# Turning the row maxima's parts with float32r products in place of float32 transposes, in a two-layer graph attention kernel

## The chip, the cores and the metric

The kernel runs on one core of a Trainium2 chip. The metric is the device time of one execution in microseconds (us); lower is better. Names of engines: PE is TensorE (matmul), PEld its weight load, DVE VectorE, ACT ScalarE, POOL GpSimd, SP SyncE, which here only issues DMAs.

## The reference, cut to what matters

The inputs are x (16, 512, 256) in float32 and a 0/1 adjacency adj (16, 512, 512). Two layers follow one another, each with a residual and a layer norm:

```python
# layer 0: 8 heads of 32 dimensions
q, k, v = [(x @ W + b).reshape(bs, n, 8, 32) for W, b in ((Wq, bq), (Wk, bk), (Wv, bv))]
logits = einsum('bqhd,bkhd->bhqk', q, k) / sqrt(32)
logits = where(adj > 0, logits, -1e9)
attn   = softmax(logits, axis=-1)
out    = relu(einsum('bhqk,bkhd->bqhd', attn, v).reshape(bs, n, 256) @ Wo + bo)
x      = layernorm(x + out)
# layer 1: additive graph attention
h      = x @ W.T;  e = leaky_relu(h @ a1 + (h @ a2).T, 0.2)
attn   = softmax(where(adj == 0, -1e9, e), axis=2)
x      = layernorm(x + elu(attn @ x))
```

The softmax of layer 0 subtracts the maximum of each query's row of logits; the change is in how this maximum travels.

## The kernel before, in words

**Order of the work.** The 16 batches run through a software pipeline written out by hand. One loop over a stage number `s` stands in each engine's program, and each step in it names its batch by an offset (`s + 1`, `s`, `s - 1`, ...). An engine works strictly in the written order. Semaphores connect the engines. The eight banks of PSUM are four pairs; the pair `m_bank` goes round among all small uses in the order of `M_ORDER`.

**Logits twice.** For each head and each tile of 128 queries, `row_scores` (L850) makes the logits with the queries on the partitions, and DVE's `maximum` (L596) adds the mask and takes the maximum of each row into `maxes`. Later `scores` (L875 mask, L876 logits) makes them again with the keys on the partitions, now less the query's maximum, and ACT's `weights` (L443) exponentiates them. `weigh` (L892) multiplies by v: 32 columns of weights for each of 4 heads, which go to partitions 0, 32, 64 and 96 of the output. `denominators` (L902) has the same form.

**The maxima's way.** The second set of logits has its maximum in two extra rows of `q_st` against rows of -1 in `k_st` (98 rows in place of 96). So the maximum must be turned from one number per partition to one row. This is done for each batch in two halves `g` of 4 heads:

1. ACT's `high_max` (L452) rounds `maxes` into the first part of `m_split`, in the float32r type.
2. POOL's `low_max` (L345) writes the rest, maximum less high part, into the second part.
3. PE's `turn_max` (L859) turns four blocks of 128 partitions by 8 numbers into 8 partitions by 512 of a bank of `m_bank`.
4. ACT's `take_max` (L421) copies these into `m_parts`, and SP stores that into the two rows of `q_st`.

`turn_max(s, 0)` stands in PE's order between `row_scores(s, 17)` and `row_scores(s, 18)`, and `turn_max(s, 1)` between `row_scores(s + 1, 2)` and `scores(s, 3, 0)`.

**Number types on PE.** The logits and the projections to q, k (L818) and v (L836) multiply operands of type float32r, a rounded float32. `weigh`, `denominators`, the projection out (L918) and the graph's sum (L963) multiply plain float32. The other turns, of `f_col` (L938) and of the graph's weights (L949), are transposes in plain float32, as those of `turn_max` are. The operands of a product: the first is the stationary one (weights), the second the moving one, whose columns stream. In the turns, the data are the weights and the identity streams.

Of the kernel before, what the change touches and what calls it, by code (L numbers as in the profile page):

```python
# [5 lines left out]
ALU = mybir.AluOpType  # L6
ACT = mybir.ActivationFunctionType
AX_X = mybir.AxisListType.X
F32 = mybir.dt.float32
F32R = mybir.dt.float32r  # L10
# [8 lines left out]
P = 128  # L19
# [6 lines left out]
def build_program(nc, x, xT, adj, adjT, Wq, bq, Wk, bk, Wv, bv, Wo, bo, W1, a1, a2, out):  # L26
# [3 lines left out]
    NT = N // P  # L30
    FT = D // P
    G = FT
    HG = H // G
# [5 lines left out]
    with ExitStack() as ctx:  # L39
        def sb(name, shape, dt=F32):  # L40
            return ctx.enter_context(nc.sbuf_tensor(name, shape, dt))
# [4 lines left out]
        def sem(name):  # L46
            return ctx.enter_context(nc.semaphore(name))
# [7 lines left out]

        ident = sb("ident", [P, P])
        ident_bf = sb("ident_bf", [P, P], BF16)
        ones = sb("ones", [P, P])
        minus_half = sb("minus_half", [P, NT])
        wq_h, wq_l = sb("wq_h", [P, FT, D], F32R), sb("wq_l", [P, FT, D], F32R)  # L60
# [17 lines left out]
        mask_t = [sb(f"mask_t{i}", [P, NT, N], BF16) for i in range(2)]  # L78
        mask_g = [sb(f"mask_g{i}", [P, NT, N], BF16) for i in range(3)]
        maxes = sb("maxes", [P, NT, H])  # L80
        m_split = sb("m_split", [P, NT, 2, HG])
        m_parts = sb("m_parts", [2 * HG, N], F32R)

        bias_rows = sb("bias_rows", [P, 1, D], F32R)
# [51 lines left out]
        max_done, mh_done, msplit_done = sem("max_done"), sem("mh_done"), sem("msplit_done")  # L136
# [15 lines left out]
        def here(b):  # L152
            return 0 <= b < B

        def hold(eng, spare):
            eng.sem_inc(spare, 1)
# [148 lines left out]
        @block.gpsimd  # L305
        def _(pool):
            def split_xT(b):
                if not here(b):
                    return
                pool.wait_ge(xh_done, b + 1)  # L310
                pool.tensor_tensor(xT_l[:], xT_in[:], xT_h[:].bitcast(F32), ALU.subtract).then_inc(xl_done, 1)  # L311

            def add_keys(b, u, j):
                if not here(b):
                    return
                g, t = divmod(u, NT)
                pool.wait_ge(exp_done, b * CH + HG * u + j + 1)
                if t == 1:
                    if j == 0 and b * G + g > 0:
                        pool.wait_ge(den_ready, b * G + g)  # L320
                    pool.tensor_tensor(psums[:, j, :], probs[(u - 1) % 2][:, j, :], probs[u % 2][:, j, :],  # L321
                                       ALU.add).then_inc(add_done, 1)
                else:
                    pool.wait_ge(add_done, b * ADDS + (g * 3 + t - 2) * HG + j + 1)
                    pool.tensor_tensor(psums[:, j, :], psums[:, j, :], probs[u % 2][:, j, :],  # L325
                                       ALU.add).then_inc(add_done, 1)

            def deviation1(b):
                if not here(b):
                    return  # L330
                pool.wait_ge(mv1_done, b * NT + NT)
                hold(pool, held_pool)
                pool.tensor_scalar(ve1[:], mv1[:, :, 1], EPS, 1.0, ALU.add, ALU.mult).then_inc(ve1_done, 1)
                pool.tensor_scalar(nmean1[:], mv1[:, :, 0], -1.0, 1.0, ALU.mult, ALU.mult).then_inc(ve1_done, 1)
                pool.wait_ge(ve1_done, b * 2 + 2)
                pool.tensor_tensor(rstd1[:], ve1[:], minus_half[:], ALU.pow).then_inc(rstd1_done, 1)
                pool.wait_ge(rstd1_done, b * 2 + 1)
                pool.tensor_tensor(shift1[:], nmean1[:], rstd1[:], ALU.mult).then_inc(rstd1_done, 1)

            def low_max(b, g):  # L340

                if not here(b):
                    return
                pool.wait_ge(mh_done, b * G + g + 1)
                pool.tensor_tensor(m_split[:, :, 1, :].bitcast(F32R), maxes[:, :, g * HG:(g + 1) * HG],  # L345
                                   m_split[:, :, 0, :], ALU.subtract).then_inc(msplit_done, 1)

            def deviation2(b):
                if not here(b):
                    return  # L350
                pool.wait_ge(mv2_done, b * NT + NT)
                hold(pool, held_pool)
                pool.tensor_scalar(ve2[:], mv2[:, :, 1], EPS, 1.0, ALU.add, ALU.mult).then_inc(ve2_done, 1)
                pool.tensor_scalar(nmean2[:], mv2[:, :, 0], -1.0, 1.0, ALU.mult, ALU.mult).then_inc(ve2_done, 1)  # L354
                pool.wait_ge(ve2_done, b * 2 + 2)
                if b > 0:
                    pool.wait_ge(outn_done, b * NT)
                pool.tensor_tensor(rstd2[:], ve2[:], minus_half[:], ALU.pow).then_inc(rstd2_done, 1)  # L358
                pool.wait_ge(rstd2_done, b * 2 + 1)
                pool.tensor_tensor(shift2[:], nmean2[:], rstd2[:], ALU.mult).then_inc(rstd2_done, 1)  # L360

            pool.memset(ones[:], 1.0).then_inc(c_pool, 1)
            pool.memset(minus_half[:], -0.5).then_inc(c_pool, 1)
            pool.wait_ge(c_pool, 1)
            pool.affine_select(out=ident[:], in_=ones[:], compare_op=ALU.is_equal, fill=0.0, base=0,
                               pattern=[[-1, P]], channel_multiplier=1).then_inc(c_ident, 1)
            pool.memset(bias_rows[:].bitcast(F32), 0.0).then_inc(c_zero, 1)
            for s in range(FIRST, LAST):
                add_keys(s - 2, 6, 3); add_keys(s - 2, 7, 0); add_keys(s - 2, 7, 1); add_keys(s - 2, 7, 2)
                add_keys(s - 2, 7, 3); add_keys(s - 1, 1, 0); add_keys(s - 1, 1, 1); add_keys(s - 1, 1, 2)  # L370
                add_keys(s - 1, 1, 3); add_keys(s - 1, 2, 0); deviation2(s - 4); add_keys(s - 1, 2, 1)
                low_max(s - 1, 1); add_keys(s - 1, 2, 2); add_keys(s - 1, 2, 3); deviation1(s - 2)
                add_keys(s - 1, 3, 0); add_keys(s - 1, 3, 1); add_keys(s - 1, 3, 2); add_keys(s - 1, 3, 3)
                add_keys(s - 1, 5, 0); split_xT(s + 1); low_max(s, 0); add_keys(s - 1, 5, 1)
                add_keys(s - 1, 5, 2); add_keys(s - 1, 5, 3); add_keys(s - 1, 6, 0); add_keys(s - 1, 6, 1)
                add_keys(s - 1, 6, 2)
# [3 lines left out]
        def _(act):  # L380
# [64 lines left out]
            def high_max(b, g):  # L445

                if not here(b):
                    return
                act.wait_ge(max_done, b * CH + (g + 1) * HG * NT)
                if b * G + g > 0:  # L450
                    act.wait_ge(mT_ready, b * G + g)
                act.copy(m_split[:, :, 0, :].bitcast(F32R), maxes[:, :, g * HG:(g + 1) * HG]).then_inc(mh_done, 1)  # L452

            def normalise1(b, i):
                if not here(b):
# [83 lines left out]
        def _(dve):  # L539
# [190 lines left out]
            def split_heads(n, hi, lo, count):  # L730
                for c in range(FT):
                    dve.tensor_copy(by_head(hi[:, c, :]),
                                    from_head(g_p[:, n, c * D:(c + 1) * D])).then_inc(c_dve, 1)
                dve.wait_ge(c_dve, count)
                for c in range(FT):
                    dve.tensor_tensor(by_head(lo[:, c, :]), from_head(g_p[:, n, c * D:(c + 1) * D]),
                                      by_head(hi[:, c, :]).bitcast(F32), ALU.subtract).then_inc(c_split, 1)
# [21 lines left out]

            dve.wait_ge(c_ident, 1)  # L760
            dve.tensor_copy(ident_bf[:], ident[:])
            dve.wait_ge(d_wqk, 64)
            split_heads(0, wq_h, wq_l, FT)
            split_heads(1, wk_h, wk_l, 2 * FT)
# [31 lines left out]
        def _(pe):  # L796
            def open_bank(name, i, b):

                n = m_use[name, i, b]
                if n >= 2:  # L800
                    done, count = taken(*m_taken[n - 2])
                    pe.wait_ge(done, count)
                return m_bank[n % 2]
# [49 lines left out]
            def turn_max(b, g):  # L853
                if not here(b):
                    return
                bank = open_bank("max", g, b)
                pe.wait_ge(msplit_done, b * G + g + 1)
                for t in range(NT):
                    mm = pe.transpose(bank[0:2 * HG, t * P:(t + 1) * P],  # L859
                                      m_split[:, t, :, :].rearrange("p r j -> p (r j)"), ident[:])  # L860
                mm.then_inc(mT_ready, 1)

            def scores(b, u, j):
# [178 lines left out]
```

## Time and profile before

| what | value |
|---|---|
| median of 3 runs | 953.1 us (952.87 to 962.45) |
| the profiled execution, its own time | 952.05 us |
| its span, first to last instruction | 950.2 us |
| TensorE's granted clock, mean over the span | 0.982 |
| PE busy | 891.7 us (94%) |
| DVE busy | 843.5 us (89%) |
| POOL busy | 623.7 us (66%) |
| ACT busy | 610.1 us (64%) |
| the products of L859 | 128, 19.2 us busy |

The profiled execution took 1.85 us more than its span and 1.05 us less than the median of the runs. A busy time is the union of the instructions' spans on that engine. PE's matmuls overlap one another in the records, so a matmul's duration says less than the distance from its start to the next one's.

### The profile page before, as it was taken

What the parts mean: (1) busy time and instruction counts of PE and PEld (TensorE: products, weight loads), DVE (VectorE), ACT (ScalarE), POOL (GpSimd) and SP (SyncE); (2) the same over time, 40 slices, a digit from 0 to 9 for tenths busy, and PEclk for the clock granted to TensorE, in tenths of its full rate; (3) what the DMA queues carried; (4) which work ended last, traced back from release to release, by engine and by line L of the source; (5) the groups of instructions that cost most, each with busy time, mean ns of one, the idle gap of its engine ahead of it and who ended that gap; (6) DMA issues with size and microseconds to landing.
All of it is one profiled execution on the core that took longest, in us unless ns stands there. A gap on an engine that the chain in (4) does not pass through costs nothing. (4 is left out here: it accounts for less than half of the span.)

```text
span 950.2 us, 16639 instructions
## 1 busy us (share of the span) xinstructions
PE 891.7 (94%) x4744; PEld 563.7 (59%) x4744; DVE 843.5 (89%) x2183; ACT 610.1 (64%) x1201; POOL 623.7 (66%) x568
## 2 busy tenths in 40 slices
PE   3589999999999999999999999999999999999884
PEld 2445545666666666666666666756666665745353
DVE  5687998899999999999999999999999999988762
ACT  1135467575867677675767677676767767576754
POOL 1037858678676858688676867787685866868711
PEclk9699999999999999999999999999999999999997
DMA  6977866756556766655566775656566674611011
GB/s 149 181 145 136 156 112 112 155 89 136 103 136 121 156 135 113 138 117 121 119 133 133 138 152 103 138 117 120 120 142 135 116 171 72 139 19 46 4 42 45
DMA packets 68684, 111.97 MB, mean 118 GB/s; under 512 B 5617, under 2 KB 23282, under 8 KB 68594
## 3 DMA queue, kind: packets, MB, share of 16 engines
q1 hardware_dynamic: 68594, 110.91, 58.4%
q8 instruction: 39, 0.64, 0.3%
q14 instruction: 51, 0.42, 0.2%
HBM read 51.65 MB, written 8.39 MB: 63 GB/s over the span
## 5 line engine op out<-in xcount | busy, mean ns | idle before, releaser
L443 ACT ACTIVATE probs<-score_bank 128x512 f32<-128x512 f32 x512 | 298.0, 598 | 162.0 <-PE score_bank L876 85.6
L596 DVE CUSTOM_DVE_ANT_0 a_bank<-a_bank,mask_a 128x512 f32<-128x512 f32 x512 | 353.4, 692 | 38.6 <-PE a_bank L850 35.2
L325 POOL TENSOR_TENSOR psums<-psums,probs 128x512 f32<-128x512 f32 x256 | 341.3, 1361 | 3.5 <-ACT probs L443 3.4
L321 POOL TENSOR_TENSOR psums<-probs 128x512 f32<-128x512 f32 x128 | 188.8, 1500 | 166.0 <-PE m_bank L902 150.4
L876 PE MATMUL score_bank<-q_st,k_st 98*128 98x512 f32 x512 | 278.1, 545 | 2.1 <-ACT probs L443 2.1
L850 PE MATMUL a_bank<-k_st,q_st 96*128 96x512 f32 x512 | 225.7, 442 | 22.9 <-DVE maxes L596 11.9
L850 PEld LDWEIGHTS a_bank<-k_st,q_st 96*128 96x128 f32 x512 | 97.8, 191 | 104.7 <-DVE maxes L596 57.6
L875 PE MATMUL score_bank<-mask_t,ident_bf 128*128 128x512 bf16 x384 | 149.0, 388 | 2.9 <-ACT probs L443 2.7
L892 PE MATMUL o_bank<-probs,v 128*32 128x512 f32 x1024 | 136.9, 607 | 0.7 <-ACT probs L443 0.7
L963 PE MATMUL m_bank<-rows,g_pT 128*128 128x256 f32 x512 | 122.0, 383 | 0.3 <-ACT g_pT L493 0.3
L876 PEld LDWEIGHTS score_bank<-q_st,k_st 98*128 98x128 f32 x512 | 100.6, 196 | 31.1 <-issue 11.7
L963 PEld LDWEIGHTS m_bank<-rows,g_pT 128*128 128x128 f32 x512 | 97.9, 192 | 16.9 <-issue 1.7
L583 DVE TENSOR_TENSOR score_bank<-score_bank,mask_t 128x512 f32<-128x512 f32 x128 | 89.7, 700 | 7.0 <-PE score_bank L876 6.7
L875 PEld LDWEIGHTS score_bank<-mask_t,ident_bf 128*128 128x128 bf16 x384 | 37.2, 97 | 79.7 <-issue 58.9
L596 DVE DVE_READ_ACCUMULATOR2_ANT maxes<- 128x1 f32 x512 | 71.6, 140 | 0.0
L665 DVE CUSTOM_DVE_ANT_0 g_p<-rows,w 128x256 f32<-128x256 f32 x128 | 65.5, 527 | 4.6 <-ACT rows L460 4.6
L918 PE MATMUL m_bank<-wo,oT 128*128 128x256 f32 x256 | 65.4, 379 | 0.0
L311 POOL TENSOR_TENSOR xT_l<-xT_in,xT_h 128x1024 fp32r<-128x1024 f32 x16 | 37.9, 2369 | 39.3 <-ACT xT_h L388 39.3
L493 ACT COPY g_pT<-m_bank 128x512 f32<-128x512 f32 x64 | 38.2, 601 | 28.2 <-PE m_bank L949 28.2
L918 PEld LDWEIGHTS m_bank<-wo,oT 128*128 128x128 f32 x256 | 48.4, 189 | 8.7 <-issue 0.8
L892 PEld LDWEIGHTS o_bank<-probs,v 128*32 128x32 f32 x1024 | 21.7, 108 | 45.7 <-issue 39.8
L701 DVE SCALAR_TENSOR_TENSOR rows<-h1e,rows 128x512 f32<-128x512 f32 x32 | 33.5, 1048 | 16.2 <-ACT h1e L518 10.1
(100 smaller groups left out, 1393.4 us busy)
## 6 DMA issues: line engine op xcount, KB each, us to landing
adj_in<-in_adj SPq DMA_DIRECT2D x16, 1024.0 KB, 8.4
q_st<-q_h SPq DMA_DIRECT2D x64, 256.0 KB, 7.1
k_st<-k_h SPq DMA_DIRECT2D x64, 256.0 KB, 5.6
adj_in<-in_adjT SPq DMA_DIRECT2D x16, 1024.0 KB, 5.1
xT_in<-in_xT SPq DMA_DIRECT2D x16, 512.0 KB, 7.7
q_st<-q_l SPq DMA_DIRECT2D x32, 256.0 KB, 6.7
k_st<-k_l SPq DMA_DIRECT2D x32, 256.0 KB, 7.1
rows<-in_x SPq DMA_DIRECT2D x16, 512.0 KB, 3.9
```

The lines of the kernel that those rows point to most:

```text
L321: pool.tensor_tensor(psums[:, j, :], probs[(u - 1) % 2][:, j, :], probs[u % 2][:, j, :], ALU.add).then_inc(add_done, 1)
L325: pool.tensor_tensor(psums[:, j, :], psums[:, j, :], probs[u % 2][:, j, :], ALU.add).then_inc(add_done, 1)
L443: act.activation(probs[u % 2][:, j, :], score_bank[c % 2][:], ACT.Exp, scale=SCALE).then_inc(exp_done, 1)
L583: dve.tensor_tensor(bank, bank, mask_t[b % 2][:, t, :], ALU.add).then_inc(added_done, 1)
L596: dve.tensor_tensor_reduce(a_bank[n % 2][:], a_bank[n % 2][:], mask_a[b % 2][:, t, :], 1.0, -3.0e38, ALU.add, ALU.max, maxes[:, t, h:h + 1 ...
L665: dve.tensor_tensor_reduce(g_p[:, 0, (n % 2) * D:(n % 2 + 1) * D], rows[b % 2][:, t, :], w12[:, n % 2, :], 1.0, 0.0, ALU.mult, ALU.add, f_ ...
L850: pe.matmul(a_bank[n % 2][:], q_st[b % 2][0:3 * HD, h, t * P:(t + 1) * P], k_st[b % 2][0:3 * HD, h, :], start=True, stop=True).then_inc(sa ...
L875: pe.matmul(bank, ident_bf[:], mask_t[b % 2][:, t, :], start=True, stop=False)
L876: pe.matmul(bank, k_st[b % 2][0:KR, h, t * P:(t + 1) * P], q_st[b % 2][0:KR, h, :], start=c in ADDED, stop=True).then_inc(sb_ready, 1)
L892: mm = pe.matmul(o_bank[g][HD * j:HD * (j + 1), :], v[b % 2][:, t, h * HD:(h + 1) * HD], probs[u % 2][:, j, :], start=(t == 0), stop=(t == ...
L918: mm = pe.matmul(dst, oT[:, g, t * P:(t + 1) * P], wo[:, g, :], start=False, stop=(k == 1 and g == G - 1))
L963: mm = pe.matmul(dst, g_pT[:, t, r * P:(r + 1) * P], rows[b % 2][:, t, :], start=(t == 0), stop=(t == NT - 1))
```

## The change

`turn_max` no longer calls PE's transpose, which works in a mode of its own, on plain float32 operands. It calls an ordinary matmul with the same weights (`m_split`, 8 columns) and the same moving operand, an identity of 128 columns. Both are now declared as float32r: `m_split` is allocated in that type, and a new identity `ident_r` is copied once by DVE ahead of the loop. In the program as it is built, a call on PE with at most 32 columns of weights is given a tile of 32 of the array's columns: `weigh`, `denominators` and the transposes of `turn_max` carry one, and the new products name no other.

```diff
+        ident_r = sb("ident_r", [P, P], F32R)
...
-        m_split = sb("m_split", [P, NT, 2, HG])
+        m_split = sb("m_split", [P, NT, 2, HG], F32R)
...
-                pool.tensor_tensor(m_split[:, :, 1, :].bitcast(F32R), maxes[:, :, g * HG:(g + 1) * HG],
-                                   m_split[:, :, 0, :], ALU.subtract).then_inc(msplit_done, 1)
+                pool.tensor_tensor(m_split[:, :, 1, :], maxes[:, :, g * HG:(g + 1) * HG],
+                                   m_split[:, :, 0, :].bitcast(F32), ALU.subtract).then_inc(msplit_done, 1)
...
-                act.copy(m_split[:, :, 0, :].bitcast(F32R), maxes[:, :, g * HG:(g + 1) * HG]).then_inc(mh_done, 1)
+                act.copy(m_split[:, :, 0, :], maxes[:, :, g * HG:(g + 1) * HG]).then_inc(mh_done, 1)
...
             dve.wait_ge(c_ident, 1)
             dve.tensor_copy(ident_bf[:], ident[:])
+            dve.tensor_copy(ident_r[:], ident[:])
             dve.wait_ge(d_wqk, 64)
...
                 for t in range(NT):
-                    mm = pe.transpose(bank[0:2 * HG, t * P:(t + 1) * P],
-                                      m_split[:, t, :, :].rearrange("p r j -> p (r j)"), ident[:])
+
+                    mm = pe.matmul(bank[0:2 * HG, t * P:(t + 1) * P],
+                                   m_split[:, t, :, :].rearrange("p r j -> p (r j)"), ident_r[:],
+                                   start=True, stop=True)
                 mm.then_inc(mT_ready, 1)
```

## Rows read from the trace of the kernel before

**Rows 1.** The page: busy time by engine, and the span in 40 slices.

```profile
PE 891.7 (94%) x4744; PEld 563.7 (59%) x4744; DVE 843.5 (89%) x2183; ACT 610.1 (64%) x1201; POOL 623.7 (66%) x568
...
PE   3589999999999999999999999999999999999884
...
DVE  5687998899999999999999999999999999988762
```

**Rows 2.** Windows of one batch's length, busy time of each engine.

```profile
core 0: us, PE busy (x) PEld busy (x) DVE busy (x) ACT busy (x) POOL busy (x), PEclk, DMA share, GB/s
...
279.70:333.60 53.90, 53.90 (x295) 34.70 (x294) 51.12 (x137) 37.81 (x76) 39.21 (x36) 1.00 0.64 128
...
603.10:657.00 53.90, 53.90 (x295) 34.71 (x294) 51.14 (x137) 37.82 (x76) 39.21 (x36) 1.00 0.65 128
```

**Rows 3.** Waits from 171.9 to 819.2 us: total, times, longest.

```profile
PEld score_bank L875 <- issue: 45.3, 156, 0.8
...
PEld a_bank L850 <- DVE maxes L596: 30.2, 36, 0.8
PEld o_bank L892 <- issue: 29.8, 96, 0.4
DVE a_bank L596 <- PE a_bank L850: 20.4, 48, 0.7
...
ACT m_parts L421 <- PE m_bank L859: 7.4, 12, 0.9
```

**Rows 4.** The line L859 in the same stretch.

```profile
L859 PE MATMUL m_bank<-ident,m_split x100: 270/272/274, 172.0 to 819.0; 128*8 128x128 f32 x100
```

**Rows 5.** PE's timeline around `turn_max(s, 1)`: start us, length us.

```profile
494.92 0.58 PE L850 MATMUL a_bank<-k_st,q_st 96*128 96x512 f32 x1
495.34 0.60 PE L859 MATMUL m_bank<-ident,m_split 128*8 128x128 f32 x4
495.77 0.38 PE L875 MATMUL score_bank<-mask_t,ident_bf 128*128 128x512 bf16 x1
495.80 0.59 PE L876 MATMUL score_bank<-q_st,k_st 98*128 98x512 f32 x1
496.23 0.40 PE L850 MATMUL a_bank<-k_st,q_st 96*128 96x512 f32 x1
```

**Rows 6.** Groups by line and form: busy us, mean ns of one.

```profile
L892 PE MATMUL o_bank<-probs,v 128*32 128x512 f32 x1024 | 136.9, 607 | 0.7 <-ACT probs L443 0.7
L963 PE MATMUL m_bank<-rows,g_pT 128*128 128x256 f32 x512 | 122.0, 383 | 0.3 <-ACT g_pT L493 0.3
L949 PE MATMUL m_bank<-ident,g_p 128*128 128x128 f32 x256 | 39.0, 276 | 1.6 <-ACT g_p L484 1.2 <-DVE oT L607 0.2 <-ACT g_pT L493 0.2
```

**Rows 7.** PE's timeline: products of float32r and of plain float32, 256 columns.

```profile
451.21 0.28 PE L836 MATMUL m_bank<-wv_h,xT_h 128*128 128x256 f32 x1
451.33 0.28 PE L836 MATMUL m_bank<-wv_l,xT_h 128*128 128x256 f32 x1
451.45 0.28 PE L836 MATMUL m_bank<-wv_h,xT_l 128*128 128x256 f32 x1
...
452.50 1.89 PE L963 MATMUL m_bank<-rows,g_pT 128*128 128x256 f32 x8
```

**Rows 8.** PE's timeline around a `weigh`.

```profile
467.21 0.60 PE L859 MATMUL m_bank<-ident,m_split 128*8 128x128 f32 x4
467.57 0.48 PE L850 MATMUL a_bank<-k_st,q_st 96*128 96x512 f32 x1
467.89 0.39 PE L875 MATMUL score_bank<-mask_t,ident_bf 128*128 128x512 bf16 x1
...
468.44 1.07 PE L892 MATMUL o_bank<-probs,v 128*32 128x512 f32 x8
469.44 0.50 PE L876 MATMUL score_bank<-q_st,k_st 98*128 98x512 f32 x1
```

**Rows 9.** The weight loads of the same stretch.

```profile
466.98 0.54 PEld L859 LDWEIGHTS m_bank<-ident,m_split 128*8 128x8 f32 x4
...
469.44 0.19 PEld L876 LDWEIGHTS score_bank<-q_st,k_st 98*128 98x128 f32 x1 [0.84 <-issue]
```

**Rows 10.** PE's timeline where `denominators` is followed by `weigh`.

```profile
482.81 1.06 PE L902 MATMUL m_bank<-psums,ones 128*32 128x512 f32 x8
483.69 0.61 PE L892 MATMUL o_bank<-probs,v 128*32 128x512 f32 x4
```

**Rows 11.** DVE's timeline at the start.

```profile
1.39 0.30 DVE L761 CAST ident_bf<-ident 128x128 bf16<-128x128 f32 x1 [1.39 <-POOL ident L365]
6.76 1.89 DVE L732 CAST wq_h<-g_p 128x256 fp32r<-128x256 f32 x2 [5.07 <-DMA bk_col<-in_bk]
```

## The prediction

> **What bounds the kernel now.** I read the page first. PE is busy 94% of the span, DVE 89%; in the slices both stand at 9 from the fourth or fifth to near the end [rows 1]. So the page leaves two candidates. The windows of one batch's length tell them apart: a batch takes 53.9 us, PE is busy in all 53.90 of them, DVE in 51.1, and neighbouring batches agree to some hundredths [rows 2]. The waits from 171.9 to 819.2 us show who follows whom. PE itself has no entry. Its weight load has some, but while a weight load waits the product ahead still runs; DVE's entry is a wait for PE, 20.4 us in 48 pieces [rows 3]. In these 647 us (12 batches) PE's own queue sets the pace, and what a step costs there goes to the end in full. Of the 128 turns of L859 100 lie here, that is 25 of the 32 blocks of four [rows 4]. Of the other seven, five lie in the run-up and two in the run-down, where PE does wait for DVE and ACT; I count them at nothing.
>
> **What the block costs today.** A matmul's own length (272 ns) is no price, since products overlap. The price is the distance between starts. At the second turn of a batch the first transpose starts at 495.34 and the next other product at 495.77: 0.43 us for four [rows 5]. The same from the group's length: (0.60 - 0.272) / 3 = 0.109 us each [rows 4, 5], 0.44 for four. Entering it costs nothing extra: from L850 at 494.92 to 495.34. The weights of the first were loaded while the product before still ran: their load begins at 466.98, the product at 467.21 [rows 8, 9]. I take 0.44 us for a block.
>
> **What comes in its place.** Four products of float32r, 8 columns of weights, 128 moving columns. No row has that form, so three terms have to be set.
>
> First, the stream. Float32r with 256 moving columns starts every 0.12 us (451.21, 451.33, 451.45) [rows 7]; by the column, 128 take 0.06 us. Plain float32 is the other end. L963 starts a record every (1.89 - 0.38) / 7 = 0.216 us for 256 columns [rows 6, 7], and has 512 records where the code makes 16 x 4 x 4 = 256 products, so two records each: 0.43 us for 256 columns, 0.216 for 128. The transposes have one record each (256 of L949 for 256 calls [rows 6]) and lie in between at 0.109. So one product costs between 0.06 and 0.216 us. I take 0.06, since L836 is the nearest row by type, and the only thing that differs is the number of columns.
>
> Second, the tile. An ordinary product of so few output columns is laid on 32 of the array's columns, as `weigh` and `denominators` are. Those rows show that going in and out of such a tile isn't free. In: from the mask's product L875 at 467.89 to the first L892 at 468.44 are 0.55 us, with one L876 between; elsewhere the same two products take 0.46 (L875 at 495.77 to L850 at 496.23) [rows 5, 8]. That is 0.09 us. Out: the 8 records of L892 hold PE for 1.00 us, 468.44 to 469.44, when another form follows [rows 8]; the 8 records of L902, followed by L892 of the same form, take 0.88 (482.81 to 483.69) [rows 10]. That is 0.12 us. The weight load agrees: behind L892 it has been idle 0.84 us and starts in the moment of its own product, 469.44, not ahead of it [rows 9]. The switch has a price between 0 (the turn of today, 8 columns wide and given the same tile by the program, pays none [rows 5]) and 0.21 us. I take 0.21, since the rows that are ordinary products of few columns pay it, and the row that doesn't is a transpose.
>
> The Trainium skill (TensorEngine Tiling (Array Packing), Restrictions) says that column tiling and the transpose mode of float32 exclude each other. That would be why today's narrow transposes show no switch, and the trace agrees so far that they show none.
>
> Third, the loads of weights. With 8 columns they are small (four in 0.54 us, paced by the products) [rows 9], and I take them as hidden. Where they aren't, the bound is in the third case below.
>
> Sum of a block: 0.09 + 4 x 0.06 + 0.12 = 0.45 us against 0.44. Over 25 blocks this is +0.3 us.
>
> **The rest of the edits.** DVE copies one more 128x128 identity ahead of the loop, about the 0.30 us of L761; behind it DVE idles 5.07 us for the DMA of bk [rows 11]. This idle time covers it; uncovered it would be 0.3 us, once. ACT's and POOL's instructions on `m_split` only change the type they are declared in; they wrote the rounded type already. No wait is added or moved and no queue passed. `take_max` waits for the block's end (7.4 us in 12 pieces [rows 3]) on an engine that is 70% busy (37.8 of 53.9 [rows 2]), so a shift of some hundredths there is nothing.
>
> The profiled execution took 952.05 us, 1.85 more than its span; with +0.3 it is 952.4. The median of the runs is 1.05 higher, so the forecast is 953.4 us.
>
> **The rivals.**
>
> Case A, no switch: the product stays on the full array and streams at 0.06. The second turn of a batch falls to 0.24, a saving of 0.20 us. Behind the first turn comes an L850 with 128 columns of float32r weights. L836 shows such weights loaded every 0.12 us [rows 7], and only 0.06 of that fits under the last product, so the saving there is 0.14. The mean is 0.17, times 25 is 4.3 us: 949 us by the median. DVE wouldn't take over at once, since it has 2.8 us a batch left against 0.34 saved [rows 2], though its maxima release weight loads of L850 36 times in the stretch [rows 3], so some of the 4.3 may be kept back. For it: today's narrow transposes. Against it: L892 and L902.
>
> Case C, with the switch and a slower product: loads of weights into the same 32 columns that don't overlap, or a stream at the transposes' 0.109. Then 0.09 + 4 x 0.109 + 0.12 = 0.65, +0.21 us a block, +5.3 us: 958.6 us by the median. The Trainium skill (Perfetto Trace Analysis, Transposes) advises transposes over standard matmuls for turning, as they skip arithmetic. By that the product would be no faster than 0.109, which is this case; the rows so far speak against it, 0.12 for twice the columns.
>
> Case D, slower than before: the type brings nothing with so narrow a moving operand, and the product costs what plain float32 costs, 0.216. This is also the case in which the change doesn't do what it says. With the switch a block is 0.09 + 0.86 + 0.12 = 1.07 us, +0.63, times 25 is +15.8: 969 us. Without the switch it is +0.42, +10.5: 964 us. It decides from the point where a product takes more than about 0.15 us, at which 25 blocks have lost over 9 us. All float32r products of this trace have 256 columns or more, so no row excludes that fewer are dearer, and none shows it.
>
> A stall as rival, PE's block waiting for POOL's low part, has no room: in the stretch L859 has no wait at all, and the block's length doesn't change the time at which it starts within a batch.
>
> **How the numbers follow.** I give the forecast 0.50, A 0.15, C 0.20, D 0.15. The range leaves D out and takes in A and C, with two us for the spread of runs: 947.5 to 961. The likeliest case alone, with the switch between 0.19 and 0.24 and the product between 0.055 and 0.07, is 953 to 955. A measurement of this kernel can tell about 1% (9.5 us) from no change. Only D crosses that, and its milder form with an even chance of falling just over it, so slower 0.14, same 0.84. Faster by 1% would need 0.38 us from a block of 0.44, so 0.02.
>
> **What would show it.** In the profile after, four L859-records from first start to the next other product are 0.24 us apart with a further 0.1 before and behind (forecast), 0.24 bare (A), 0.44 and more (C), 0.86 (D). The load of the weights of the first product starts with the product and no longer 0.23 us ahead of it; the next load behind the block shows an idle time ended by issue. The period of a batch is 53.9 + 0.02 us; A gives 53.55, C 54.3, D 54.7 to 55.2. If L859 has 256 records in place of 128, each product is done in two passes, and D is right. What would break the whole frame is a change of the order in which PE and DVE wait: a wait on PE of its own inside 170 to 820 us.

## The result, and the profile after

| what | before | after |
|---|---|---|
| median of 19 runs | 952.85 us (951.4 to 962.45) | 948.94 us (945.4 to 955.81) |
| ratio to before, 95% interval | | 0.9955 (0.9936 to 0.9974) |
| profiled execution, its span | 950.2 us | 945.6 us |

The kernel became faster by 0.45%, 4.3 us by the ratio, with an interval of 0.26% to 0.64%. That is within the 1% that the prediction called the same, inside its range of 947.5 to 961, and on the other side of no change than its 953.4. It is the time of case A (949 us), which had got a chance of 0.15.

The page after, busy time by engine, answers to [rows 1]. PE has fewer microseconds (886.1 in place of 891.7), DVE about as many as before (844.6 and 843.5). PE's records are not complete, 4666 against 4744 weight loads, so the counts say nothing here:

```profile
PE 886.1 (94%) x4666; PEld 560.3 (59%) x4744; DVE 844.6 (89%) x2184; ACT 610.5 (65%) x1201; POOL 624.1 (66%) x568
```

A window of one batch's length in the middle answers to [rows 2]. It is 53.6 us long in place of 53.9, and PE is still busy in all of it:

```profile
core 0: us, PE busy (x) PEld busy (x) DVE busy (x) ACT busy (x) POOL busy (x), PEclk, DMA share, GB/s
278.80:332.40 53.60, 53.60 (x291) 34.52 (x295) 51.16 (x137) 37.86 (x76) 39.22 (x36) 1.00 0.65 129
```

The line of the product, now L862, in the stretch of the same 25 blocks, answers to [rows 4], and the two waits to [rows 3]. In the whole kernel the line has 128 records, as before, so a product is one record and not two:

```profile
L862 PE MATMUL m_bank<-ident_r,m_split x100: 218/221/225, 171.6 to 814.8; 128*8 128x128 f32 x100
...
PEld a_bank L852 <- DVE maxes L597: 30.2, 36, 0.8
...
DVE a_bank L597 <- PE a_bank L852: 15.8, 35, 0.7
```

First and last start give the period of a batch. From the first block to the last are 12 batches, and the last product of a block starts 0.33 us after its first before, 0.18 us after. Before: (819.0 - 172.0 - 0.33) / 12 = 53.89 us. After: (814.8 - 171.6 - 0.18) / 12 = 53.59 us. The stretch has shrunk by 3.8 us (647.0 to 643.2), and the whole span by 4.6. The other 0.8 us lie outside, 0.4 ahead of the stretch (172.0 to 171.6) and 0.4 behind it. The seven blocks there may have given them, but this isn't shown: in the run below that costs the same by the batch (a transpose on float32r) the stretch starts at 172.2, and from the last start to the end are 129.1 us in place of 130.8, so single executions differ by more than that.

PE's timeline at the second turn of a batch answers to [rows 5], and that at the first, ahead of a `weigh`, to [rows 8]:

```profile
492.73 0.58 PE L852 MATMUL a_bank<-k_st,q_st 96*128 96x512 f32 x1
493.15 0.40 PE L862 MATMUL m_bank<-ident_r,m_split 128*8 128x128 f32 x4
493.39 0.39 PE L879 MATMUL score_bank<-mask_t,ident_bf 128*128 128x512 bf16 x1
...
464.94 0.40 PE L852 MATMUL a_bank<-k_st,q_st 96*128 96x512 f32 x1
465.17 0.41 PE L862 MATMUL m_bank<-ident_r,m_split 128*8 128x128 f32 x4
465.42 0.44 PE L852 MATMUL a_bank<-k_st,q_st 96*128 96x512 f32 x1
465.70 0.39 PE L879 MATMUL score_bank<-mask_t,ident_bf 128*128 128x512 bf16 x1
```

The second turn takes 0.24 us (493.15 to 493.39) in place of 0.43. Its entry costs nothing, 0.42 us from L852 as before. At the first turn the way from its start to L879 is 0.53 us (465.17 to 465.70) in place of 0.68 (467.21 to 467.89 in [rows 8]). The weight loads, which answer to [rows 9], show no sign of the switch. The block's loads begin at 464.94, 0.23 us ahead of the first product; those of L896, the `weigh`, begin only at 466.25 with their own product, and ahead of the load behind them PEld has been idle for 0.84 us. (The page puts the idle time ahead of L896 down to ACT here, and to issue in the kernel before; the product starts 0.51 us after the one ahead of it in both.)

```profile
464.94 0.45 PEld L862 LDWEIGHTS m_bank<-ident_r,m_split 128*8 128x8 f32 x4
465.36 0.19 PEld L852 LDWEIGHTS a_bank<-k_st,q_st 96*128 96x128 f32 x1
...
466.25 0.16 PEld L896 LDWEIGHTS o_bank<-probs,v 128*32 128x32 f32 x8 [0.34 <-ACT probs L444]
467.24 0.19 PEld L880 LDWEIGHTS score_bank<-q_st,k_st 98*128 98x128 f32 x1 [0.84 <-issue]
```

At the start DVE's new copy, 0.23 us, lies in the idle time that was foreseen for it [rows 11]:

```profile
1.54 0.23 DVE L763 CAST ident_r<-ident 128x128 fp32r<-128x128 f32 x1
6.79 1.61 DVE L733 CAST wq_h<-g_p 128x256 fp32r<-128x256 f32 x1 [5.02 <-DMA bk_col<-in_bk]
```

### The profile page after: what moved, and what is told of

Read it like the earlier page. It is cut to its first block and busy times, and to the rows that moved or that the text cites. A ratio compares the mean times of both kernels' runs of the same rounds, so it can differ in the third digit from the quotient of the medians.

```text
span 945.6 us, 16562 instructions
## 1 busy us (share of the span) xinstructions
PE 886.1 (94%) x4666; PEld 560.3 (59%) x4744; DVE 844.6 (89%) x2184; ACT 610.5 (65%) x1201; POOL 624.1 (66%) x568
## 5 line engine op out<-in xcount | busy, mean ns | idle before, releaser
L852 PE MATMUL a_bank<-k_st,q_st 96*128 96x512 f32 x512 | 225.1, 441 | 23.5 <-DVE maxes L597 12.3
L852 PEld LDWEIGHTS a_bank<-k_st,q_st 96*128 96x128 f32 x512 | 97.7, 191 | 104.7 <-DVE maxes L597 57.9
L896 PE MATMUL o_bank<-probs,v 128*32 128x512 f32 x1024 | 136.9, 607 | 0.7 <-ACT probs L444 0.7
L879 PE MATMUL score_bank<-mask_t,ident_bf 128*128 128x512 bf16 x308 | 119.6, 388 | 3.0 <-ACT probs L444 2.7
L879 PEld LDWEIGHTS score_bank<-mask_t,ident_bf 128*128 128x128 bf16 x384 | 37.2, 97 | 79.6 <-issue 61.1
L666 DVE CUSTOM_DVE_ANT_0 g_p<-rows,w 128x256 f32<-128x256 f32 x128 | 68.0, 547 | 4.6 <-ACT rows L461 4.6
L896 PEld LDWEIGHTS o_bank<-probs,v 128*32 128x32 f32 x1024 | 21.7, 108 | 45.8 <-issue 35.4
```

The source lines that it names most:

```text
L666: dve.tensor_tensor_reduce(g_p[:, 0, (n % 2) * D:(n % 2 + 1) * D], rows[b % 2][:, t, :], w12[:, n % 2, :], 1.0, 0.0, ALU.mult, ALU.add, f_ ...
L852: pe.matmul(a_bank[n % 2][:], q_st[b % 2][0:3 * HD, h, t * P:(t + 1) * P], k_st[b % 2][0:3 * HD, h, :], start=True, stop=True).then_inc(sa ...
L879: pe.matmul(bank, ident_bf[:], mask_t[b % 2][:, t, :], start=True, stop=False)
L896: mm = pe.matmul(o_bank[g][HD * j:HD * (j + 1), :], v[b % 2][:, t, h * HD:(h + 1) * HD], probs[u % 2][:, j, :], start=(t == 0), stop=(t == ...
```

## The experiments

All kernels start from the changed one. The question was why the narrow float32r product doesn't pay what the narrow products of `weigh` pay, and which of the two things that changed, the mode (transpose or ordinary product) and the type, brought the gain. Periods are worked out as above from the first and the last start of the 25 blocks.

**An ordinary product in plain float32.**

```diff
-                                   m_split[:, t, :, :].rearrange("p r j -> p (r j)"), ident_r[:],
+                                   m_split[:, t, :, :].rearrange("p r j -> p (r j)").bitcast(F32), ident[:],
```

> The turn is an ordinary product as in the change, but with both operands in plain float32 (8 columns of weights, output from partition 0). Each product should be two records of 0.108 us, 0.86 us a block. Theory 1: the switch of tile that L892 pays (0.09 us in, 0.12 us out) belongs to narrow products of plain float32, and float32r isn't laid on a narrow tile; then the first weight load of the block starts with its product, a block takes 1.07 us from the end of what is ahead to the start of what is behind, the period of a batch rises from 53.59 to about 55.2 us, and the time to about 969 us. Theory 2: the switch belongs to output positions other than 0, or to several positions at once; then the load stays ahead of its product, the block takes 0.86 us, the period is 54.8 and the time about 964 us.

971.7 us, ratio 1.018 (1.012 to 1.025). The line's records in the stretch, then PE's timeline and the weight loads around a first turn:

```profile
L862 PE MATMUL m_bank<-ident,m_split x200: 272/273/277, 174.6 to 840.0; 128*8 128x128 f32 x100
...
477.67 0.40 PE L852 MATMUL a_bank<-k_st,q_st 96*128 96x512 f32 x1
478.00 1.04 PE L862 MATMUL m_bank<-ident,m_split 128*8 128x128 f32 x8
478.97 0.50 PE L852 MATMUL a_bank<-k_st,q_st 96*128 96x512 f32 x1
...
478.00 0.75 PEld L862 LDWEIGHTS m_bank<-ident,m_split 128*8 128x8 f32 x8 [0.38 <-issue]
478.97 0.19 PEld L852 LDWEIGHTS a_bank<-k_st,q_st 96*128 96x128 f32 x1 [0.22 <-issue]
```

Each product is two records, 0.109 us each, (1.04 - 0.27) / 7 = 0.11. The entry is 0.33 us from L852 in place of 0.23, so 0.1 more; the block is 0.97 us, 0.1 more than 8 x 0.109. Both loads, the block's and the one behind it, start with their own product. The period is 55.39 us, (840.0 - 174.6 - 0.77) / 12, the 0.77 being the way from the first to the last start of a block. This is theory 1, which had 55.2 (theory 2 had 54.8): the same shape at the same place pays the switch in plain float32 and doesn't in float32r. The blocks themselves account for about 0.1 us a batch less than the period has grown.

**The same with its output on partitions 32 to 39.**

```diff
-                    mm = pe.matmul(bank[0:2 * HG, t * P:(t + 1) * P],
+                    mm = pe.matmul(bank[32:32 + 2 * HG, t * P:(t + 1) * P],
-                act.copy(m_parts[:], bank_of("max", g, b)[0:2 * HG, :]).then_inc(mrow_done, 1)
+                act.copy(m_parts[:], bank_of("max", g, b)[32:32 + 2 * HG, :]).then_inc(mrow_done, 1)
```

> As the plain float32 product, but the output stands on partitions 32 to 39. Theory 1 (the switch belongs to narrow plain float32 products wherever they stand): the same as with the output from partition 0, period 55.2, time about 969 us. Theory 2 (it belongs to positions other than 0): this one pays the switch and the one from partition 0 doesn't, 0.21 us more a block, 5 us more in time (969 against 964 us).

973.9 us, ratio 1.022 (1.015 to 1.028), against 971.7 in four runs each. PE's timeline:

```profile
479.37 0.40 PE L852 MATMUL a_bank<-k_st,q_st 96*128 96x512 f32 x1
479.70 1.04 PE L862 MATMUL m_bank<-ident,m_split 128*8 128x128 f32 x8
480.67 0.50 PE L852 MATMUL a_bank<-k_st,q_st 96*128 96x512 f32 x1
```

The entry, 0.33, and the block, 0.97, are the same to the hundredth, and with starts from 176.3 to 841.8 the period is 55.39 us too. Between these two positions the price doesn't differ. The intervals of the two times overlap, and the middle of the run has no part in the 2 us between the medians: of the 2.1 us between the spans of the two profiled executions (971.3 and 973.4), 1.7 lie ahead of the stretch (174.6 and 176.3).

**A transpose in its own mode, on float32r.**

```diff
-                    mm = pe.matmul(bank[0:2 * HG, t * P:(t + 1) * P],
-                                   m_split[:, t, :, :].rearrange("p r j -> p (r j)"), ident_r[:],
-                                   start=True, stop=True)
+                    mm = pe.transpose(bank[0:2 * HG, t * P:(t + 1) * P].bitcast(F32R),
+                                      m_split[:, t, :, :].rearrange("p r j -> p (r j)"), ident_r[:])
```

> A transpose in its own mode, as before the change, but on float32r operands. Theory A: the mode sets the price; starts are 0.108 us apart as in plain float32, a block takes 0.44 us, the period is 53.9 and the time is that of the kernel before, about 953 us. Theory B: the type sets the price and the mode nothing; starts are 0.06 us apart, the period is 53.6 and the time about 949 us.

948.5 us, ratio 0.9937 (0.9910 to 0.9965): the time of the change.

```profile
L862 PE MATMUL m_bank<-ident_r,m_split x100: 218/221/225, 172.2 to 815.4; 128*8 128x128 f32 x100
...
493.72 0.40 PE L862 MATMUL m_bank<-ident_r,m_split 128*8 128x128 f32 x4
493.95 0.39 PE L878 MATMUL score_bank<-mask_t,ident_bf 128*128 128x512 bf16 x1
```

The records have the durations of the change's (218/221/225 ns), the block takes 0.23 us, and the period is 53.59 us. With 8 columns of weights in float32r the mode does nothing for the time, and with the mode kept, transpose before and here, the type gives the whole gain. In plain float32 the mode does count: 53.89 us a batch as transposes before, 55.39 as ordinary products.

**The four products issued twice.**

```diff
-                for t in range(NT):
+                for t in (*range(NT), *range(NT)):
```

> The change's four products are issued twice in each block. If PE's queue is the pace and a product costs 0.06 us, a block grows by 0.24 us, the period from 53.59 to 54.07, and the time by 25 x 0.24 = 6 us to about 955 us. If the saving of the change had been given by something other than PE's queue (less waiting of ACT for the block), the period would stay at about 53.6 and the time near 949 us.

955.1 us, ratio 1.0015 (0.9983 to 1.0046), above the interval of the change (0.9936 to 0.9974).

```profile
L862 PE MATMUL m_bank<-ident_r,m_split x200: 218/222/225, 172.6 to 822.9; 128*8 128x128 f32 x100
...
306.75 0.65 PE L862 MATMUL m_bank<-ident_r,m_split 128*8 128x128 f32 x8
307.23 0.45 PE L852 MATMUL a_bank<-k_st,q_st 96*128 96x512 f32 x1
```

Eight products take (0.65 - 0.22) / 7 = 0.061 us each. The last starts 0.43 us after the first, so the period is (822.9 - 172.6 - 0.43) / 12 = 54.16 us. So the batch grew by 0.57 us, 0.29 a block, and not by 0.24. PE's queue is the pace, the first of the two expectations, with 0.05 us a block more than the products themselves take.

**Four more products with 128 columns of weights.** They go ahead of the change's four, into the same columns, and are overwritten in the rows that are read.

```diff
+                for t in range(NT):
+                    pe.matmul(bank[:, t * P:(t + 1) * P], wq_h[:, 0, 0:P], ident_r[:], start=True, stop=True)
                 for t in range(NT):
```

> Ahead of the change's four narrow products each block gets four more float32r products with 128 columns of weights (a constant tile of wq_h, whose result the narrow ones overwrite in the rows that are read). Theory 1, loads set the price: float32r weights of 128 columns load every 0.107 to 0.12 us, so the added four cost 0.45 us a block against 0.24 to 0.28 for the narrow ones added in the run with doubled products; the period is 54.5 us, the time about 960 us. Theory 2, columns set it: 0.06 us each with wide weights too, period 54.15, time 955 us.

959.6 us, ratio 1.0077 (1.0049 to 1.0106). The starts of the change's own line, then PE's timeline at a second turn, and the group of the added weight loads with the mean length of one (192 ns):

```profile
L864 PE MATMUL m_bank<-ident_r,m_split x100: 220/223/224, 173.6 to 826.8; 128*8 128x128 f32 x100
...
282.05 0.56 PE L861 MATMUL m_bank<-ident_r,wq_h 128*128 128x128 f32 x4
282.45 0.40 PE L864 MATMUL m_bank<-ident_r,m_split 128*8 128x128 f32 x4
...
L861 PEld LDWEIGHTS m_bank<-ident_r,wq_h 128*128 128x128 f32 x128 | 19.2, 192 | 3.9 <-issue 1.6
```

The period is 54.42 us, 0.83 more than the change, 0.42 a block: 0.104 us for each wide product against 0.071 for each narrow one that was added. Theory 1 (54.5 us) is borne out, theory 2 (54.15) is not: with 128 moving columns in both, the width of the weights makes the difference. That it does so by their load is the likely reading, and the next run supports it.

**The same four as transposes in their own mode.**

```diff
+                for t in range(NT):
+                    pe.transpose(bank[:, t * P:(t + 1) * P].bitcast(F32R), wq_h[:, 0, 0:P], ident_r[:])
                 for t in range(NT):
```

> The same four wide products, but issued as transposes in PE's own mode on float32r. Theory 1, the mode changes nothing here either: as with the wide products, 0.45 us a block and about 960 us. Theory 2, the mode loads weights faster (128 columns of float32 took 141 ns in the transposes of L949 before, and 190 ns in products): then the four are limited by their columns, 0.06 us each, period 54.15, time 955 us.

957.1 us, ratio 1.0043 (1.0013 to 1.0074).

```profile
L864 PE MATMUL m_bank<-ident_r,m_split x100: 220/222/225, 175.6 to 826.6; 128*8 128x128 f32 x100
...
283.76 0.46 PE L861 MATMUL m_bank<-ident_r,wq_h 128*128 128x128 f32 x4
284.06 0.40 PE L864 MATMUL m_bank<-ident_r,m_split 128*8 128x128 f32 x4
...
L861 PEld LDWEIGHTS m_bank<-ident_r,wq_h 128*128 128x128 f32 x128 | 14.5, 141 | 4.5 <-issue 0.7
```

The period is 54.24 us, 0.33 more a block, 0.081 us for each. That lies between the two expectations and nearer to theory 2. With wide weights the mode is worth some 0.02 us a turn by the periods; its 128 columns load in 141 ns by the records here, 192 ns in the ordinary products. The whole times alone wouldn't show it, since their intervals overlap.

**Four narrow products in bfloat16 ahead.**

```diff
+                for t in range(NT):
+                    pe.matmul(bank[0:2 * HG, t * P:(t + 1) * P], ident_bf[:, 0:2 * HG], ident_bf[:], start=True,
+                              stop=True)
                 for t in range(NT):
```

> Ahead of the change's four products each block gets four bfloat16 products of 8 columns of weights and 128 moving columns into the same eight partitions (the identity's, overwritten). Theory 1, any narrow ordinary product is laid on a narrow tile except those of float32r: the block pays 0.19 us for going in and out besides 4 x 0.055, so 0.41 us, period 54.4, time about 959 us. Theory 2, only the two-pass products of plain float32 pay it: 0.22 us a block, period 54.05, time about 954.5 us.

960.4 us, ratio 1.0065 (1.0022 to 1.0108).

```profile
L865 PE MATMUL m_bank<-ident_r,m_split x100: 220/223/228, 173.1 to 827.2; 128*8 128x128 f32 x100
...
226.80 0.58 PE L852 MATMUL a_bank<-k_st,q_st 96*128 96x512 f32 x1
227.31 0.39 PE L861 MATMUL m_bank<-ident_bf 128*8 128x128 bf16 x4
227.63 0.41 PE L865 MATMUL m_bank<-ident_r,m_split 128*8 128x128 f32 x4
...
227.31 0.20 PEld L861 LDWEIGHTS m_bank<-ident_bf 128*8 128x8 bf16 x4 [0.35 <-issue]
227.63 0.21 PEld L865 LDWEIGHTS m_bank<-ident_r,m_split 128*8 128x8 f32 x4
```

A second turn of a batch: from L852 to the first bfloat16 product are 0.51 us, where before it was 0.42, so the entry is 0.09. The four start 0.056 us apart, (0.39 - 0.22) / 3, and the first float32r product comes 0.32 us after the first of them in place of 0.22: 0.1 for going out again, between two products of the same 8 columns. Both loads start with their own product. The period is 54.49, 0.45 a block, where theory 1 had 54.4 and theory 2 54.05. So the switch belongs to narrow ordinary products of bfloat16 and plain float32 alike, and float32r stands outside. That the price is paid even from 8 columns to 8 speaks for float32r products not being laid as the bfloat16 ones are; it doesn't show how they are laid.

**The graph's turns as float32r transposes too.** This takes the transpose on float32r above and does the same in `turn_graph`. All that is written to `g_p` is rounded to float32r for it, which changes the arithmetic of layer 1: its logits and attention weights are rounded.

```diff
-                    mm = pe.transpose(bank[:, r * P:(r + 1) * P], g_p[:, r, t * P:(t + 1) * P], ident[:])
+                    mm = pe.transpose(bank[:, r * P:(r + 1) * P].bitcast(F32R), g_p[:, r, t * P:(t + 1) * P].bitcast(F32R), ident_r[:])
...
-            weight(g_p[:, 0, :], Wq, d_wqk)
+            weight(h1[:, 0:2, :].rearrange("p t d -> p (t d)"), Wq, d_wqk)
```

> The maxima's parts and the graph's weights are both turned by transposes in their own mode on float32r; what is written to g_p (leaky logits, their masked values, the exponentials) is rounded to float32r for it, and the weight matrices are staged in h1, h1e and oT at the start in place of g_p. Theory 1, the mode's price for 128 columns of weights is 0.084 us in float32r against 0.109 in plain float32: 16 turns a batch save 0.4 us, the period falls from 53.59 to about 53.2 us, and the time by 12 to 13 batches of 0.4, some 5 us, to about 943.5 us. Theory 2, DVE, 51.1 us busy a batch, or ACT's copies begin to hold PE back: the period stays at 53.4 or above and the time at 946 to 949 us.

947.1 us in six runs beside 955.3 of the kernel before on the same chip, ratio 0.9908 (0.9872 to 0.9944).

```profile
L862 PE MATMUL m_bank<-ident_r,m_split x100: 218/221/225, 177.7 to 816.5; 128*8 128x128 f32 x100
...
482.52 0.46 PE L952 MATMUL m_bank<-ident_r,g_p 128*128 128x128 f32 x4
482.82 0.39 PE L878 MATMUL score_bank<-mask_t,ident_bf 128*128 128x512 bf16 x1
```

The period is 53.22 us, as theory 1 has it: 0.37 less than the change, and DVE doesn't hold PE back. By the ratios it is the fastest kernel here, 0.5% below the change, but the intervals overlap (up to 0.9944 here, from 0.9936 there), so this is shown for the period and not for the whole time. The 943.5 us of theory 1 answer to 944.1 by the ratio (0.9908 x 952.85). The profiled execution lost some of the gain at one place near the start, where a single instruction of DVE took 7.28 us:

```profile
96.10 7.28 DVE L545 TENSOR_SCALAR mask_a<-adj_in 128x2048 bf16<-128x2048 int32 x1
```

## Why the prediction was wrong

**What bounds the kernel: right.** PE's queue is the pace from 170 to 820 us, before and after. Doubling the products lengthens the batch; removing a part of their time shortens it; and none of the changed kernel's waits in that stretch is PE's own.

**The block today, 0.44 us: right**, 0.43 at the second turn and four times 0.109 by its own records.

**The stream, 0.06 us for a product: right.** The four records follow one another by (0.40 - 0.22) / 3 = 0.06 us. So 256 columns could be scaled down to 128 by the column. This term divided A and the forecast from C and D, and no row had excluded D.

**The switch of tile, "I take 0.21": this step failed.** It was the second term, and it is zero. I had two kinds of rows: ordinary products in plain float32 that pay it, and a plain float32 transpose of the same 8 columns that doesn't. I sorted them by mode, ordinary product against transpose. What was missing was the other property in which the new product differs from both, the type float32r, which no narrow row of the trace had. The runs showed it in pairs: the same ordinary product of the same shape pays 0.1 + 0.1 us in plain float32, at either position, and nothing in float32r; and on float32r the transpose and the product cost the same. The price itself was well read from the rows of `weigh` (0.09 in and 0.12 out in the prediction, 0.1 and 0.1 here); it was laid on a product that doesn't owe it.

The sentence of the Trainium skill (TensorEngine Tiling (Array Packing), Restrictions) that I set beside this step puts transposes of float32r next to those of float32; about ordinary products of float32r it says nothing, and it was these that I had to price. The advice of the Trainium skill (Perfetto Trace Analysis, Transposes) to prefer transposes for turning makes no difference for narrow weights in float32r, where both modes gave 53.59 us a batch. It is borne out for narrow weights in plain float32, 53.89 against 55.39 us, and for float32r weights of 128 columns, 0.081 against 0.104 us for a turn.

**Case A, by its own steps.** It foresaw 0.20 us at the second turn and 0.14 at the first, and the runs gave 0.19 and 0.15. Behind the first turn about 0.05 us do come back, where A foresaw 0.06 for the load of L852's 128 columns: from L852's record to the next are 0.28 us, elsewhere 0.24. The sum of both is 0.34 us a batch, and the batch became shorter by 0.30. The missing 0.04 us comes back in PE's own order, in steps of 0.01 us and less among the products in the 5 us behind the second turn. There, from the block's start to the L850 (now L852) behind the next projection to v, the way was 4.86 us (495.34 to 500.20) and is 4.71 (493.15 to 497.86), a saving of 0.15 where 0.19 were had directly behind the block:

```profile
500.20 0.39 PE L850 MATMUL a_bank<-k_st,q_st 96*128 96x512 f32 x1
...
497.86 0.40 PE L852 MATMUL a_bank<-k_st,q_st 96*128 96x512 f32 x1
```

No wait of PE accompanies it. The run with doubled products and its 0.05 us a block show the same thing with the other sign. What it is stays open. That the whole time met A's so closely is in part luck: the stretch gave 3.8 us of A's 4.3, and the rest lies outside it, where A had counted nothing and where single executions differ by more than that.

**The rest: right.** The copy of the identity is hidden, the edits on `m_split` cost nothing (ACT's takes 204 ns and POOL's 222, before 204 and 220), and DVE has not taken over, though its waits for PE fell from 20.4 to 15.8 us. The 958.6 us of case C is a slip of 0.2, since its 0.21 us a block on the 953.1 of before give 958.4; nothing hangs on it.

**The chances.** I gave 0.85 to cases with the switch or with a dear product and 0.15 to A. For a term that rested on an analogy across two differences (mode and type), with one row on either side, the split between the forecast and A should have been near even.

## What to carry to other kernels

Find out first whether PE's queue is the pace; if it is, the distance between starts is the price of a product, and a hundred of them at 0.05 us are worth the look. On such a queue a narrow turn (few columns of weights) is cheapest in float32r, in either mode, of the forms tried here, and a wide one as a float32r transpose; both need data that may be rounded to float32r. In plain float32 a narrow turn should stay a transpose. And when a price has to be taken from another row, write down everything in which the two differ: the property that decides may be one that neither row was chosen for.

## What the runs showed of the hardware

- Narrow ordinary products (8 columns of weights) in bfloat16 and plain float32 cost PE about 0.1 us on the way in and 0.1 on the way out, and at both ends the load of the next weights starts with its own product and not ahead of it. Products and transposes in float32r and transposes in plain float32, with the same 8 columns, cost neither. Whether float32r is laid on the whole array here, or on the tile without a price, wasn't tried.
- 128 moving columns against 8 columns of weights: 0.06 us in float32r (product or transpose), 0.056 in bfloat16, 0.109 as a plain float32 transpose, 0.218 as a plain float32 product in two records.
- One float32r product with 128 columns of weights adds 0.104 us, one transpose in float32r 0.081, one narrow product 0.071 (all three with what the queue adds around them).
- A mask of 128x2048 on DVE, 1.2 to 2.4 us in the change's profile, once took 7.28 us in another. No run was made on its cause.
